# One block for the whole layer: buffers laid over those of other stages, weights split in the last batch, first feed-forward tiles beside the last merge chunk

## The chip, the core and the metric

The kernel runs on one core of a Trainium2 chip. The metric is the device time of one launch in microseconds (us). Five engines have instruction streams of their own and meet only at semaphores: TensorE (PE), VectorE (DVE), ScalarE (ACT), GpSimd (POOL) and SyncE (SP), which here only starts transfers. A PE instruction of the trace is a matmul (PE) or the load of its stationary operand (PEld).

## The reference

One transformer layer on 4 sequences of 1024 tokens, width 512, 16 heads of 32, feed-forward width 2048, all in float32:

```python
q = layernorm(x) @ wq.T + bq;  k = ctx @ wk.T + bk;  v = ctx @ wv.T + bv
x = x + tanh(g_x) * (softmax(q k.T / sqrt(32)) v @ wo.T + bo)
h = round8(layernorm(x) @ w1 + b1)                # round8: multiples of 1/256
h = piecewise_linear_gelu(h)                      # 33 breakpoints on [-4, 4]
x = x + tanh(g_f) * round8(h @ w2 + b2)
```

## The kernel before, in words

Every float32 product that needs full accuracy is made of three matmuls: ACT writes a rounded high part of each operand, DVE or POOL the difference (the low part), and PE adds hi x hi, hi x lo and lo x hi (`split3`). Weights are split on the core as well.

There are four stages, in three `Block`s with a barrier between blocks.

*Projection* (`project_pass`, block 1): 8 chunks of 512 tokens. Each chunk makes 12 tiles of 12 matmuls in 3 PSUM banks (`pj`): 4 of keys, 4 of values with the transposes of the normalised x between them, 4 of queries. ACT adds the bias for the high part (`high`, L437), DVE makes the low part (`low`, L506) and by that frees the bank. Before the first chunk SP loads the key weights and the first context chunk as one transfer of 1 MB each (L341, L342), then value weights, x, biases and query weights; ACT splits all three weights (`w_high`, L424) before it reads a tile.

*Attention* (`attend_pass`, same block): a batch has 8 halves (4 groups of 4 heads, two halves of 512 queries), each of 8 steps of 128 keys. PE takes steps in pairs: 8 score tiles (`scores`, L811, a ring of 3 banks) mixed with 8 tiles of the next half's maxima (`scores_for_max`, L225), then probabilities times V of two steps (`weigh_v`, L825), and in three of four pairs the sum of probabilities with a matrix of ones (`weigh_ones`, L845). ACT takes the exponentials (`exps`, L739), DVE the maxima (L232), POOL adds probabilities of several steps, so that the ones need fewer matmuls (`add_pair`, L702, L706). The last pair of the last half is summed by PE straight from the probabilities (L833). DVE and POOL then normalise (`spread`, `invert`, `gather`, `normalise`), and SP stores oT.

*Merge* (`merge_pass`, block 2): 16 chunks of 256 tokens. PE projects the attention output in two groups of 12 matmuls (`project`, L1174) and transposes the normalised rows of the chunk before (8 small matmuls, L1189). DVE adds the residual (L1130), takes moments, makes the low part of the chunk after next (`o_low`, L1117) and normalises (L1148). POOL computes 1/sigma (L1050, L1052), adds the bias to the next x (`add_bias`, L1044) and makes the low part of a sixteenth of the 8 MB of feed-forward weights (L1056); ACT makes that share's high part (L1101), squares for a bound on the norms (L1092), the copy of the transposes (L1080) and the high part of the chunk after next (L1070). SP loads oT, x and a share, and stores x2 and xnT. In the order of each engine a step's work stands as DVE: residual, moments, `o_low` of n+2, normalise n; ACT: squares of n-1, copy of n-1, `o_high` of n+2, share n; POOL: 1/sigma of n, bias of n+1, share n.

*Feed-forward* (`feed_pass`, block 3): 128 tiles, each `first` (12 matmuls into one of 4 banks, L1567), a chain on DVE, ACT and POOL for the piecewise-linear function, and `second` (8 matmuls, L1583; 12 in a wider version). Before it PE sums the squares of w1 (64 matmuls of one column, L1605), DVE checks a bound, and each engine reads the count and branches to the 8- or 12-matmul program (`branch`, L1298). `first` runs 4 tiles ahead of `second`.

## Time and profile before

| | us |
|---|---|
| median of 3 runs | 1942.29 |
| lowest, highest | 1941.71, 1948.43 |
| the profiled execution | 1942.26 |
| its span, first to last instruction | 1940.5 |
| PE busy | 1851.9 (95%) |
| DVE, ACT, POOL busy | 1467.4, 1065.4, 1110.3 |

PE is busy 95% of the span. The times of the table are whole executions; "span" leaves 1.8 us outside of the first and last instruction. A matmul of 512 columns issues each 0.23 us at the full clock, while its row shows about 0.40 us, because matmuls overlap in the pipeline; durations of groups of matmuls are therefore read from start to start, or from the chain of waits, which gives the time of a group as a whole.

### The profile page before, as it was taken

What the parts mean: (1) busy time and instruction counts of PE and PEld (TensorE: products, weight loads), DVE (VectorE), ACT (ScalarE), POOL (GpSimd) and SP (SyncE); (2) the same over time, 40 slices, a digit from 0 to 9 for tenths busy, and PEclk for the clock granted to TensorE, in tenths of its full rate; (3) what the DMA queues carried; (4) which work ended last, traced back from release to release, by engine and by line L of the source; (5) the groups of instructions that cost most, each with busy time, mean ns of one, the idle gap of its engine ahead of it and who ended that gap; (6) DMA issues with size and microseconds to landing.
All of it is one profiled execution on the core that took longest, in us unless ns stands there. A gap on an engine that the chain in (4) does not pass through costs nothing. (4 is left out here: it accounts for less than half of the span.)

```text
span 1940.5 us, 26922 instructions
## 1 busy us (share of the span) xinstructions
PE 1851.9 (95%) x9290; PEld 1235.0 (64%) x9290; DVE 1467.4 (76%) x2499; ACT 1065.4 (55%) x1878; POOL 1110.3 (57%) x434
## 2 busy tenths in 40 slices
PE   7999997999999999999999996886999999999997
PEld 5888884555455455555545534665888888888886
DVE  6445665788888888888888825985888888888976
ACT  3223223666666666666666663555655655655654
POOL 1000003899999899998999994982333433333332
PEclk9999999999999999999999998997999999999999
DMA  7568549343233343443330007992010220210210
GB/s 265 210 222 242 203 156 232 60 88 74 65 71 66 83 89 88 88 88 82 88 83 18 12 12 235 347 309 84 1 66 2 65 65 1 65 65 0 66 44 23
DMA packets 120024, 200.07 MB, mean 103 GB/s; under 512 B 10966, under 2 KB 43734, under 8 KB 119894
## 3 DMA queue, kind: packets, MB, share of 16 engines
q1 hardware_dynamic: 119900, 198.58, 35.4%
q8 instruction: 58, 0.95, 0.2%
q14 instruction: 66, 0.54, 0.1%
HBM read 122.43 MB, written 75.50 MB: 102 GB/s over the span
## 5 line engine op out<-in xcount | busy, mean ns | idle before, releaser
L232 DVE TENSOR_REDUCE att_mx<-att_sm 128x1 f32<-128x512 f32 x1024 | 626.4, 681 | 154.1 <-PE att_sm L225 154.1
L739 ACT ACTIVATE att_probs<-att_st 128x512 f32<-128x512 f32 x1024 | 522.2, 604 | 278.4 <-PE att_st L811 275.2
L706 POOL TENSOR_TENSOR att_psum<-att_probs 128x2048 f32<-128x2048 f32 x95 | 434.9, 4578 | 125.7 <-ACT att_probs L739 125.7
L225 PE MATMUL att_sm<-att_ks,att_qs 96*128 96x512 f32 x1024 | 431.6, 423 | 11.2 <-DMA att_qs<-att_m_rows 10.2
L1413 POOL TENSOR_TENSOR ffn_a<-ffn_a,ffn_v 128x512 f32<-128x512 f32 x128 | 219.2, 1713 | 385.6 <-DVE ffn_v L1434 385.6
L811 PE MATMUL att_st<-att_qs,att_ks 98*128 98x512 f32 x1024 | 391.0, 403 | 2.2 <-ACT att_probs L739 1.8
L225 PEld LDWEIGHTS att_sm<-att_ks,att_qs 96*128 96x128 f32 x1024 | 193.2, 189 | 193.4 <-issue 87.2
L702 POOL TENSOR_TENSOR att_psum<-att_psum,att_probs 128x2048 f32<-128x2048 f32 x64 | 294.0, 4594 | 9.5 <-POOL att_psum L702 0.5
L825 PE MATMUL att_o<-att_probs,att_vg 128*32 128x512 f32 x2048 | 245.7, 597 | 0.0
L811 PEld LDWEIGHTS att_st<-att_qs,att_ks 98*128 98x128 f32 x1024 | 191.5, 190 | 73.4 <-ACT att_probs L739 31.6
L1356 ACT ACTIVATE ffn_g<-ffn_v,ffn_lower_bias 128x512 f32<-128x512 f32 x128 | 92.8, 725 | 234.7 <-DVE ffn_v L1434 234.7
L1567 PE MATMUL ffn_h<-ffn_x_hi,wf_hi 128*128 128x512 f32 x512 | 205.3, 401 | 4.3 <-DVE ffn_x_lo L1488 4.3
L1583 PE MATMUL ffn_acc<-wf_lo,ffn_y 128*128 128x512 f32 x512 | 203.1, 397 | 0.0
L1583 PE MATMUL ffn_acc<-wf_hi,ffn_y 128*128 128x512 f32 x512 | 202.4, 395 | 0.0
L1567 PE MATMUL ffn_h<-ffn_x_lo,wf_hi 128*128 128x512 f32 x512 | 202.2, 395 | 0.0
L1567 PE MATMUL ffn_h<-ffn_x_hi,wf_lo 128*128 128x512 f32 x512 | 201.7, 394 | 0.0
L1444 DVE TENSOR_TENSOR ffn_g<-ffn_g 128x512 f32<-128x512 f32 x128 | 103.9, 812 | 67.2 <-ACT ffn_g L1357 65.8
L415 POOL TENSOR_TENSOR prj_rstd<-prj_mv,prj_eps_half 128x4 f32<-128x4 f32 x8 | 1.6, 200 | 248.8 <-DVE prj_mv L489 248.8
L825 PEld LDWEIGHTS att_o<-att_probs,att_vg 128*32 128x32 f32 x2048 | 56.5, 109 | 122.7 <-ACT att_probs L739 64.2
L1567 PEld LDWEIGHTS ffn_h<-ffn_x_hi,wf_hi 128*128 128x128 f32 x512 | 97.2, 190 | 27.0 <-DVE ffn_x_lo L1488 4.3
L1567 PEld LDWEIGHTS ffn_h<-ffn_x_lo,wf_hi 128*128 128x128 f32 x512 | 96.7, 189 | 25.0
L1583 PEld LDWEIGHTS ffn_acc<-wf_lo,ffn_y 128*128 128x128 f32 x512 | 96.2, 188 | 23.5
(136 smaller groups left out, 2757.1 us busy)
## 6 DMA issues: line engine op xcount, KB each, us to landing
att_qs<-q_hi SPq DMA_DIRECT2D x64, 256.0 KB, 9.6
att_ks<-k_hi SPq DMA_DIRECT2D x32, 512.0 KB, 9.6
prj_ct<-in_ctxT SPq DMA_DIRECT2D x8, 1024.0 KB, 9.3
prj_xt<-in_x SPq DMA_DIRECT2D x8, 1024.0 KB, 11.8
k_hi<-prj_kh SPq DMA_DIRECT2D x8, 1024.0 KB, 4.7
k_lo<-prj_kl SPq DMA_DIRECT2D x8, 1024.0 KB, 6.8
v<-prj_vt SPq DMA_DIRECT2D x8, 1024.0 KB, 4.4
att_qs<-q_lo SPq DMA_DIRECT2D x32, 256.0 KB, 8.0
```

What stands on the lines that cost most here:

```text
L225: nc.tensor.matmul(self.sm_ps[i % RING][:], self.qs[g][0:STACK, half, j, st * P:(st + 1) * P], self.ks[g][0:STACK, j, th * NT:(th + 1) * N ...
L232: nc.vector.tensor_reduce(self.mx2[h % 2][:, i // SB, i % SB:i % SB + 1], self.sm_ps[i % RING][:], AX_X, ALU.max).then_inc(self.sm_read, 1)
L702: nc.gpsimd.tensor_tensor(total[:], total[:], probs[:, step % PS], ALU.add).then_inc(sum_done, 1)
L706: nc.gpsimd.tensor_tensor(total[:], probs[:, e % PS], probs[:, e % PS + 1], ALU.add).then_inc(sum_done, 1)
L739: nc.scalar.activation(probs[:, s % PS, j], st_ps[(GH * s + j) % SCORES % RING][:], ACT.Exp, scale=SCALE).then_inc(exp_done, 1)
L811: nc.tensor.matmul(st_ps[i % RING][:], ks[g][0:MROWS, j, kt * P:(kt + 1) * P], qs[g][0:MROWS, half, j], start=True, stop=True).then_inc(st ...
L825: mm = nc.tensor.matmul(o_ps[j * DH:(j + 1) * DH], vg[g][:, kt, j * DH:(j + 1) * DH], probs[:, s % PS, j], start=(kt == 0), stop=(kt == KT ...
L1356: nc.scalar.activation(g0[:, s % 2], v[:, s % 2], ACT.Gelu, bias=lower_bias[:])
L1413: nc.gpsimd.tensor_tensor(a[:, b], a[:, b], v[:, b], ALU.subtract).then_inc(f_done, 1)
L1444: nc.vector.tensor_tensor(g1[:, b], g1[:, b], g0[:, b], ALU.subtract).then_inc(d_done, 1)
L1567: mm = nc.tensor.matmul(h_ps[s % HB][:], lhsT, rhs, start=(j == 0), stop=(j == len(products) - 1))
L1583: mm = nc.tensor.matmul(acc[t][:], lhsT, rhs, start=(f == 0 and j == 0), stop=(f == KF - 1 and j == len(products) - 1))
```

## The change

Everything stands in one block, without barriers between the stages. To make room, buffers get a side of the memory and are laid over buffers whose stage is over. With that:

- *Start.* Key weights and the first context chunk come in 4 pieces of 256 KB each, in turn, and are split piece by piece; PE takes the first two key tiles together, piece by piece (`first_chunk`). The query weights are split behind the first key tiles. The two gates are loaded here, and 5 instead of 3 small transfers are waited for. The first chunk has its own order of value tiles and transposes.
- *Last batch.* w1 (4 MB) is loaded when the first group of heads is done; ACT makes its high part in 16 pieces, one in each of the steps 36 to 51, and the high part of `wo` in steps 54 to 57, of two merge chunks at 58 and 60 (`early_highs`). DVE makes the low parts at step 63, ahead of the last `spread` (`early_lows`). The last three pairs of steps are summed straight from the probabilities (`weigh_bare`); POOL no longer adds them.
- *Merge.* Only w2 is split here, in shares half as large (128x512). x has three buffers instead of two, is turned into x2 in place, and its load waits for the store of x2 three chunks earlier. The split of oT is in place. POOL's order is now bias of n+1, share n, 1/sigma of n. The squares of w1 and their sum lie within the stage.
- *Feed-forward.* The first x chunk is loaded and split within the merge. PE runs `first` of tiles 0 and 1 before the transposes of chunk 15, tile 2 behind them.

The rows below are instructions in the order of an engine; names are buffers, and what stands in brackets are the semaphores waited for. PE at the end of the last batch, before (the last two pairs, the remaining four scores, and the merge's first matmul):

```order
L811 MATMUL att_st<-att_qs,att_ks 128x512 [waits att_exp_done] x4
L825 MATMUL att_o<-att_probs,att_vg 32x512 [waits att_exp_done]
L825 MATMUL att_o<-att_probs,att_vg 32x512 x3
L825 MATMUL att_o<-att_probs,att_vg 32x512 [waits att_exp_done]
L825 MATMUL att_o<-att_probs,att_vg 32x512 x3
L845 MATMUL att_den<-att_psum,att_ones 32x512 [waits att_sum_done]
L845 MATMUL att_den<-att_psum,att_ones 32x512 x3
L833 MATMUL att_den<-att_probs,att_ones 32x512 x8
L1618 UNCONDITIONAL_BRANCH
L1160 UNCONDITIONAL_BRANCH [waits barrier_Pool_Activation_PE_DVE_SP_release]
L1174 MATMUL mrg_po<-mrg_wo_hi,mrg_o_hi 128x512 [waits mrg_o_lo_done,mrg_wo_lo_done,mrg_consts]
```

and now (L945 is `weigh_bare`, L908 the scores, L922 `weigh_v`, L1465 the merge's `project`, which writes into banks that were attention's):

```order
L908 MATMUL att_st<-att_qs,att_ks 128x512 [waits att_exp_done] x4
L945 MATMUL att_den<-att_probs,att_ones 32x512 [waits att_exp_done]
L945 MATMUL att_den<-att_probs,att_ones 32x512 x7
L922 MATMUL att_o<-att_probs,att_vg 32x512 [waits att_exp_done]
L922 MATMUL att_o<-att_probs,att_vg 32x512 x3
L922 MATMUL att_o<-att_probs,att_vg 32x512 [waits att_exp_done]
L922 MATMUL att_o<-att_probs,att_vg 32x512 x3
L1449 UNCONDITIONAL_BRANCH
L1465 MATMUL att_sm<-mrg_wo_hi,mrg_o_hi 128x512 [waits att_sm_read,mrg_wo_lo_done,mrg_o_lo_done]
```

The barrier and the wait for POOL's sums are gone, and 8 matmuls on probabilities stand in each of the last three pairs instead of in one. POOL in one merge step, before:

```order
L1050 TENSOR_TENSOR mrg_rstd<-mrg_mv,mrg_consts_t 128x2 [waits mrg_aggr_done]
L1052 TENSOR_TENSOR mrg_rstd<-mrg_rstd,mrg_consts_t 128x2 [waits mrg_rstd_done]
L1044 TENSOR_TENSOR mrg_xt<-mrg_xt,mrg_bo_all 128x512 [waits mrg_x_in0]
L1044 TENSOR_TENSOR mrg_xt<-mrg_xt,mrg_bo_all 128x512
L1056 TENSOR_TENSOR wf_lo<-mrg_raw,wf_hi 128x1024 [waits mrg_share_hi]
```

and now (L1158 is the bias, L1324 the share, L1328 and L1330 are 1/sigma):

```order
L1158 TENSOR_TENSOR mrg_xt<-mrg_xt,mrg_gb 128x512 [waits mrg_x_in0,mrg_po_done]
L1158 TENSOR_TENSOR mrg_xt<-mrg_xt,mrg_gb 128x512
L1324 TENSOR_TENSOR mrg_w_lo<-mrg_w_raw,mrg_w_hi 128x512 [waits mrg_share_hi]
L1328 TENSOR_TENSOR mrg_rstd<-mrg_mv,mrg_consts_t 128x2 [waits mrg_aggr_done,mrg_consts]
L1330 TENSOR_TENSOR mrg_rstd<-mrg_rstd,mrg_consts_t 128x2 [waits mrg_rstd_done]
```

The 1/sigma of a chunk has moved behind the bias of the next one, and so behind the arrival of the next x. SP in one merge step now (the loads of oT and x, the stores of x2, named x, and xnT, and a weight share):

```order
L1298 DMA x<-mrg_xt 128x2x512 [waits mrg_x2_done]
L1133 DMA mrg_o_lo<-oT 128x4x256 [waits att_o_stored0,mrg_po_done]
L1294 DMA xnT<-mrg_xT 128x4x256 [waits mrg_xT_done]
L1128 DMA mrg_xt<-in_x 128x2x512 [waits mrg_xn_done,mrg_x2_stored2]
L1136 DMA mrg_w_raw<-in_wff 128x512 [waits mrg_share_hi]
```

The load of x now stands fourth, behind the store of xnT; before it stood second, right behind the store of x2.

The core of the diff:

```diff
@@ project_pass, SP
-            sp.dma_start(w_raw[1], weights(wkT)).then_inc(w_in[1], DMA)
-            sp.dma_start(ct[:, 0], c_v[0]).then_inc(c_in[0], DMA)
+            for k in range(KD):
+                sp.dma_start(w_raw[1][:, k], weights(wkT)[:, k]).then_inc(wk_in[k], DMA)
+                sp.dma_start(ct[:, 0, k], c_v[0][:, k]).then_inc(c0_in[k], DMA)
@@ project_pass, ACT
-            w_high(1)
-            c_high(0, 0)
             w_high(2)
-            w_high(0)
-            act.wait_ge(b_in, 3 * DMA)
+            act.wait_ge(b_in, 5 * DMA)
+            chunk(0, 0, True, first=True)
...
+                if first:
+                    w_high(0)
@@ attend_pass, PE
+            if b == LAST and 2 * q == BARE - 2:
+                weigh_ones(b, q)
+            if b == LAST and BARE <= s - 2 < BSTEPS:
+                weigh_bare(b, s // 2 - 1)
@@ attend_pass, ACT and DVE
+            if b == LAST:
+                mg.early_highs(act, s)
...
+            if b == LAST:
+                mg.early_lows(dve, s)
@@ Merge
+    def early_highs(self, act, s):
+        i = s - self.HIGHS_AT
+        if 0 <= i < 4 * KD:
...
+            nc.scalar.activation(self.w1_hi[:, k, cols], self.w1_raw[:, k, cols], ACT.Copy).then_inc(self.w1_hi_done, 1)
...
+    def early_lows(self, dve, s):
+        if s != self.LOWS_AT:
+            return
+        dve.wait_ge(self.wo_hi_done, KD)
+        nc.vector.tensor_tensor(self.wo_lo[:], self.wo_raw[:], words(self.wo_hi[:]), ALU.subtract).then_inc(self.wo_lo_done, 1)
+        self.o_low(dve, 0)
...
+        for i in range(4 * KD):
...
+            nc.vector.tensor_tensor(self.w1_lo[:, k, cols], self.w1_raw[:, k, cols], words(self.w1_hi[:, k, cols]),
+                                    ALU.subtract).then_inc(self.w1_lo_done, 1)
+        self.o_low(dve, 1)
@@ merge_pass, SP
+            if n >= 1 and n + 2 < NCH:
+                sp.wait_ge(mg.x2_stored[(n - 1) % XB], DMA * ((n - 1) // XB + 1))
+                sp.wait_ge(mg.xn_done, TT * n)
+                mg.load_x(sp, n + 2)
@@ merge_pass, POOL
+        for n in range(NCH):
+            pool.wait_ge(mg.po_done, TT * n + 1)
+            if n + 1 < NCH:
+                mg.add_bias(pool, n + 1)
+            pool.wait_ge(mg.share_hi, n + 1)
...
+            pool.wait_ge(mg.aggr_done, TT * n + TT)
@@ feed_pass, PE
+        pe.wait_ge(mg.x2_done, mg.TT * (mg.NCH - 1))
+        first(0, 0)
+        first(0, 1)
+        last_transposes(pe)
+        pe.wait_ge(mg.xT_done, mg.TB * (mg.NCH - 1))
+        first(0, 2)
+        pe.wait_ge(checked, 7)
...
+        nc.tensor.matmul(acc[1][0:1, 0:1], held[:], ones[:], start=True, stop=True).then_inc(counted, 1)
+        first(0, 3)
+        branch(pe, program)
@@ layer
+        mg.place(att)
+        fd = Feed(nc, ctx, mg, b2)
+        attend_pass(nc, lead, att, mg, block, inputs_read, store_rest, oT)
+        ends = merge_pass(nc, lead, mg, fd, block)
+        feed_pass(nc, lead, mg, fd, block, *ends, out)
```

## Rows read from the trace of the kernel before

**Rows 1.** The page's 40 slices: PE busy and DMA busy, in tenths.

```profile
PE   7999997999999999999999996886999999999997
DMA  7568549343233343443330007992010220210210
```

**Rows 2.** Timeline 0 to 26: start, duration, engine, line, tiles, idle before.

```profile
9.04 2.19 ACT L429 ACTIVATE prj_c_hi<-prj_ct 128x512 fp32r<-128x512 f32 x4 [0.51 <-DMA prj_ct<-in_ctxT]
9.70 2.50 DVE L478 TENSOR_TENSOR prj_c_lo<-prj_ct,prj_c_hi 128x512 fp32r<-128x512 f32 x4 [0.20 <-ACT prj_c_hi L429]
...
24.39 0.50 PE L556 MATMUL prj_pj<-prj_c_hi,prj_w_hi 128*128 128x512 f32 x1 [1.96 <-DVE prj_kl L506]
```

**Rows 3.** DMA issues: tiles, count, KB each, median us to landing.

```profile
prj_bv_all<-in_bv SPq DMA_DIRECT2D x1, 256.0 KB, 10.4
```

**Rows 4.** Waits, 950 to 1130: who for whom, us in total, times, longest.

```profile
ACT att_probs L739 <- PE att_st L811: 56.5, 27, 2.8
```

**Rows 5.** Timeline, end of attention and start of the merge.

```profile
1149.95 0.96 PE L811 MATMUL att_st<-att_qs,att_ks 98*128 98x512 f32 x3
...
1155.38 0.96 PE L811 MATMUL att_st<-att_qs,att_ks 98*128 98x512 f32 x3
...
1161.67 0.96 PE L811 MATMUL att_st<-att_qs,att_ks 98*128 98x512 f32 x3
1162.20 2.06 ACT L739 ACTIVATE att_probs<-att_st 128x512 f32<-128x512 f32 x4 [2.26 <-PE att_st L811]
...
1165.20 1.04 PE L845 MATMUL att_den<-att_psum,att_ones 128*32 128x512 f32 x8
...
1166.06 1.90 PE L833 MATMUL att_den<-att_probs,att_ones 128*32 128x512 f32 x16
...
1183.31 0.77 PE L1174 MATMUL mrg_po<-mrg_wo_hi,mrg_o_hi 128*128 128x512 f32 x1 [15.35 <-DVE mrg_wo_lo L1154]
```

**Rows 6.** Timeline of PE: first matmul of the merge's second chunk.

```profile
1190.62 0.50 PE L1174 MATMUL mrg_po<-mrg_wo_hi,mrg_o_hi 128*128 128x512 f32 x1
```

**Rows 7.** Timeline of a merge step, 1227 to 1238, engine by engine.

```profile
1227.49 1.50 DVE L1148 TENSOR_SCALAR mrg_xn<-mrg_x,mrg_mv,mrg_rstd 128x512 f32<-128x512 f32 x1
...
1233.77 2.93 DVE L1148 TENSOR_SCALAR mrg_xn<-mrg_x,mrg_mv,mrg_rstd 128x512 f32<-128x512 f32 x2
...
1227.24 1.46 POOL L1044 TENSOR_TENSOR mrg_xt<-mrg_xt,mrg_bo_all 128x512 f32<-128x512 f32 x1
1228.66 2.57 POOL L1056 TENSOR_TENSOR wf_lo<-mrg_raw,wf_hi 128x1024 f32 x1
1231.91 0.20 POOL L1050 TENSOR_TENSOR mrg_rstd<-mrg_mv,mrg_consts_t 128x2 f32<-128x2 f32 x1 [0.68 <-DVE mrg_mv L1139]
1232.19 0.71 POOL L1052 TENSOR_TENSOR mrg_rstd<-mrg_rstd,mrg_consts_t 128x2 f32<-128x2 f32 x1
...
1229.04 1.09 PE L1189 MATMUL mrg_tp<-mrg_ident,mrg_xn 128*128 128x128 f32 x8 [0.93 <-DVE mrg_xn L1148]
...
1231.80 0.51 SPq L1011 DMA_DIRECT2D xnT<-mrg_xT  x1
```

**Rows 8.** Groups by line over the span; DMA issues of the merge.

```profile
L496 DVE TENSOR_SCALAR prj_xn<-prj_xt,prj_mv,prj_rstd 128x512 f32<-128x512 f32 x32 | 15.3, 541 | 2.1 <-POOL prj_rstd L417 1.7
...
mrg_raw<-in_wff SPq DMA_DIRECT2D x9, 512.0 KB, 6.9
...
x<-mrg_x SPq DMA_DIRECT2D x8, 512.0 KB, 4.1
mrg_xt<-in_x SPq DMA_DIRECT2D x8, 512.0 KB, 5.5
```

**Rows 9.** Timeline of the merge's end; then the chain that ended last.

```profile
1304.39 0.40 PE L1174 MATMUL mrg_po<-mrg_wo_lo,mrg_o_hi 128*128 128x512 f32 x1
...
1329.04 5.01 PE ffn_h L1567 x12
...
1347.44 2.80 PE ffn_h L1567 x12
```

1921 lines of the change are left out of this document (1031 added, 890 removed).

## The prediction

> **What bounds the kernel now.** I read the page's 40 slices first: where is PE not at 9? In the first slice, in the four from 1213 us on (0.6, 0.8, 0.8, 0.6) and nowhere else of note [rows 1]. So the change can win only at three places, the start, the stretch around the merge, and the two seams of the merge; attention and the 128 feed-forward tiles are PE's own time. Then the timelines of these places.
>
> Start: ACT has the context at 9.04, after the key weights; PE resumes at 24.39 with its fourth tile, after a stop of 1.96 for a bank whose readers stood behind the splits of all weights [rows 2].
>
> End of attention to merge: PE's last work starts at 1166.06 and lasts 1.90, to 1167.96; the merge's first matmul comes at 1183.31, after 15.35 idle [rows 5]. Its first 24 matmuls last until about 1190.5 [rows 6], 7.2 us, where 24 at full clock take 5.6: 12 matmuls take 2.80 in the steady part [rows 9].
>
> Merge: from 1190.5 to the end of the last projection, 1304.39 + 0.23 = 1304.6, are 114.1 us for 15 chunks, 7.6 each. PE's own work is 24 matmuls of 0.233 and the transposes, 5.6 + 0.95 = 6.55 (1.09 in [rows 7], of which some overlaps). DMA is at 9 in tenths there too [rows 1]. PE waits 0.93 for xn each time [rows 7].
>
> Merge to feed-forward: 1304.6 to the end of the first tile, 1329.04 + 5.01 = 1334.05 [rows 9], are 29.4 us, of which one tile at full clock is 2.8. So 26.6 us are lost at this seam, the largest single item.
>
> **The start.** The bytes are the same, so the last piece lands where the 2 MB did, at 9.04; the first pair of pieces (0.5 MB) should land three quarters of the stream earlier, near 5. A split of a piece costs 0.55 on ACT (2.19 for 4) and 0.63 behind it on DVE (2.50 for 4) [rows 2]. PE starts at about 6.3 and has the last piece at 9.04 + 2 x 0.55 + 0.7 = 10.9; six matmuls of each piece at half clock take 2.6 us (12 took 5.01), so tiles 0 and 1 are done at about 13 and tile 2 at 16. Tile 3 needs a freed bank: ACT must see the small transfers, whose slowest took 10.4 from an issue at 6.3 [rows 3]; now two are added and they are issued some 3 us later, behind the same bytes, so about 17 to 18, and the bank is free 1.4 us on. Tile 3 starts at about 18.7 instead of 24.39; I take off 0.4 for DVE's new order. Result **-5.3**, bounds -7 (small transfers land with x) and +1 (they queue behind the query weights, and no tile starts earlier than now).
>
> The Trainium skill, page "DMA: Bandwidth & Descriptors", section "Bandwidth", says to batch transfers to 1 MiB or more for three quarters of the peak, which speaks against pieces of 256 KB. An estimate from its table, with the rate of its 64 KB row, would put the last piece near 17 instead of 9 and the gain at zero. In this trace the small transfers do not stand alone, others are in flight beside them.
>
> **The last batch.** Low parts on DVE: it idles there, since the maxima end ten steps earlier. High parts of w1: 16 copies of 0.55 on ACT, whose pause per pair of steps is 56.5 / 27 = 2.1 [rows 4]. Eight of them fall behind the second step of a pair, in that pause, and cost nothing. Eight fall between two steps, where PE's eighth score waits for a bank: at most 8 x 0.55 = 4.4, at least 0. I take the middle, **+2.5**, and 5 as the upper bound for hand-overs. Two of the copies of wo fall so in the tail, +1.1.
>
> Tail: a pair of steps without a sum took 1155.38 - 1149.95 = 5.43 [rows 5]. A sum from POOL's buffer costs PE 1.04, one from the probabilities 1.90, V for two steps as much. Now: 5.43 + 1.04 + 1.90 = 8.37, then 5.43 + 1.90 = 7.33, so the last four scores start at 1149.95 + 15.7 = 1165.65; their exponentials end 2.6 later (1161.67 to 1162.20 + 2.06), then 1.90 and 1.9 for V: 1172.05, with ACT's 1.1 more 1173.15. PE goes on at once, since weights, oT and x are there: the DVE's row of low parts starts near 1154 and takes about 15 (24 pieces of 0.63), in front of a denominator that is ready at 1170. The first projection ends at 1173.15 + 0.1 + 5.6 = 1178.9 at full clock instead of 1190.5: **-11.6**. Bounds -13 and -8 (clock falls, or DVE is 3 late).
>
> **The merge.** Here POOL's new order matters. 1/sigma of n+1 stands behind the bias of n+2, which needs x of n+2, whose transfer is issued fourth in SP's step n, behind the store of xnT of n-1. So there is a loop over two chunks, from the end of xn of n-1: to SP's store of xnT 1231.80 - 1228.99 = 2.8, and 0.5 to the next issue; landing 5.5 [rows 8]; bias 2 x 1.46 = 2.9; share, half of 2.57, 1.3; 1/sigma 1.1 (1231.91 to 1232.90 and a hand-over); xn. Alone, xn takes 0.54 a tile (prj_xn) [rows 8]; beside POOL it takes 1.5 [rows 7]. POOL is then waiting for x, so 1.1 for two. Sum 15.2, with 0.2 of hand-overs 15.4 for two chunks: **7.7 a chunk, as before**. PE would need 6.55, DVE and ACT no more than 6.3.
>
> The Trainium skill, page "SBUF — State Buffer", section "Who interferes with whom", says that VectorE in its two-port mode and GpSimd lock each other out for a whole instruction; by it xn beside a bias would cost 1.8 more, 9.6 us over the merge, if POOL were not waiting. The two durations above agree with the rule, and which holds here hangs on where x lands.
>
> The first x are loaded earlier, so chunks start fast. With S1 the end of the second projection: transposes 6.6 later; x of chunk 4 issued 2.6 after that; xn of 3 at S1 + 6.6 + 2.6 + 5.5 + 2.9 + 1.3 + 1.1 + 1.1 = 21.1; xn of 13 five loops later, 98.1; last projection ends 6.55 on, 104.7. With the 5.6 of the second projection 110.3 against 114.1: **-3.8**. Bounds by the landing: 4.1, the shortest row of the stage, gives 14.0 a loop and -12.2; 6.9, the share's, gives 16.8 and +4.6. If PE alone decides: 15 x 6.55 = 98.3, -15.8. The 64 matmuls of one column hide in PE's waits.
>
> **Into the feed-forward.** xn of 14 comes at about S1 + 106 (no oT is loaded any more), 1.3 after the last projection; then its transposes, 1.0; tiles 0 and 1; the last transposes, 1.0, whose xn is ready in 5.5 of the 6.6; tiles 2 and 3. The first y: xn of 15, squares, table load, GELU, difference, slope, value, branch, rounding come to about 17.3 after xn of 14, and PE wants it at 16.4 to 16.6, so 0.9. Lost 4.2 instead of 26.6: **-22.4**. Bounds -24 and -18.
>
> **Sum.** -5.3 + 2.5 - 11.6 - 3.8 - 22.4 = -40.6. Against the profiled execution, 1942.26: 1901.7, say **1902 us**. It stands at the median of the runs, 1942.29, so nothing is added. The ends together are about 1883 and 1923.
>
> **Rivals.**
> - *The merge is PE's.* x lands early enough (below 3.4 after its issue, or POOL catches up by the stores getting faster): merge -15.8 instead of -3.8, last wait gone: 1889. For it: fewer bytes a chunk (2.36 MB instead of 2.62); against: DMA at 9 all through. 22%.
> - *x lands later.* Three transfers stand before it in a burst. At 8 us a loop is 17.9, 2.5 x 5.5 = 14 more: 1915. For it: the shares' 6.9. 15%.
> - *The overlap doesn't come.* The first tiles run early, but then count, branch and first y keep PE waiting: a chain of 17 us which the old seam hid in its idle time. If it takes 14 longer, PE stands between tiles 3 and 4: 1916. For it: five engines must pass the branch; against: in the old seam PE went on without a stop from tile 1 to 4. 9%.
> - *Slower than before.* The loop of x is all of it: place, POOL's wait for x; price, half of each us of landing on each chunk. The gain of 40.6 is eaten when 5.5 loops are 7.4 longer, a landing of 12.9; at 14 us the kernel takes 1949. The value transfer's 10.4 at the start shows that the queue can do it. 3%.
>
> **Chances.** Forecast 50% (its own range 1895 to 1909), the others as said, 1% for what I don't see. About 0.5%, 9.7 us, is what can be told from no change. Faster by more, below 1932.6: 0.95; within 0.02; slower 0.03. The range for 8 in 10: 1887 to 1916.
>
> **What would show it.** Profile after: first PE matmul near 6, fourth tile near 18.7 (if at 22, the small transfers). In the last batch PE's waits for ACT in steps 36 to 51 grow by 2 to 3 us. PE passes from attention to merge with less than 0.5 idle and no fall of the clock. POOL's idle time before the bias is put down to the transfer of x, and xn of two tiles takes 1.1; if POOL never waits for x and the step is 6.6, the loop is wrong and the first rival holds. PE's idle time from the last projection to the second feed-forward product is below 3. A merge step above 8.2, or PE standing more than 5 us at the branch, makes the prediction wrong.

## The result, and the profile after

The changed kernel takes **1924.94 us** (median of 4 runs, 1921.39 to 1927.52) against 1944.82 in the same rounds: a ratio of 0.990, with a 95% interval of 0.9887 to 0.9913. It is faster, by 20 us, where 40.6 were forecast. The profiled execution has a span of 1919.6 against 1940.5, 20.9 less, and the account below is made between these two.

The first look is at the page after. PE and DMA, 40 slices of 48 us each:

```profile
PE   7999997999999999999999999779999999999997
...
DMA  7658549333333444343332224884010110110110
```

The hole around the merge [rows 1] has shrunk from four slices to two, but it is still there, and DMA fell from 9 to 8 in it: less was moved in each microsecond, not more. So the merge waits for something that is neither PE's work nor the transfers' rate. The stage boundaries, read from PE's timelines (start or end of the instruction named), put a number on it:

| Boundary | before | after | moved by | the stage before it, against the forecast |
|---|---|---|---|---|
| end of the projections | 306.47 | 301.88 | -4.6 | -4.6 (-5.3) |
| 65th score product of batch 0 | 369.8 | 368.5 | -1.3 | +3.3 (0) |
| 897th score product, in the last batch | 1060.4 | 1059.1 | -1.3 | 0 (0) |
| 961st score product | 1113.5 | 1114.3 | +0.8 | +2.1 (+2.5) |
| end of the merge's first projection | 1190.64 | 1179.88 | -10.8 | -11.6 (-11.6) |
| end of its last projection | 1304.79 | 1307.76 | +3.0 | **+13.7 (-3.8)** |
| first second feed-forward product | 1345.40 | 1324.61 | -20.8 | -23.8 (-22.4) |
| end of the last one | 1928.93 | 1908.12 | -20.8 | 0 (0) |

Of the 19.8 us that are missing, 17.5 lie in the merge, 3.3 at the seam from projection to attention and 0.7 in the start; the others are 1.8 better than said. Now the places themselves.

**Start.** Timeline from 6 to 22: start, duration, engine, line, operation, tiles, and idle time with what ended it.

```profile
6.02 0.77 PE L641 MATMUL prj_pj<-prj_c_hi,prj_w_hi 128*128 128x512 f32 x1 [6.02 <-DVE prj_c_lo L498]
...
13.22 2.19 ACT L437 ACTIVATE prj_w_hi<-prj_qh 128x512 fp32r<-128x512 f32 x4 [2.07 <-DMA prj_qh<-in_wvT]
...
19.69 1.84 ACT L450 ACTIVATE prj_kh<-prj_pj,prj_bqk 128x512 fp32r<-128x512 f32 x3 [4.28 <-DMA att_gates<-in_g_f]
...
21.30 0.79 PE L599 MATMUL prj_pj<-prj_c_hi,prj_w_hi 128*128 128x512 f32 x1 [4.20 <-DVE prj_kl L526]
```

PE starts where it was to start, 6.02 for 6.3, though the last of the eight pieces lands at 10.50 and not at the forecast's 9.04. Then PE stands 4.20 before the fourth tile: ACT waits 4.28 for the last of the five small transfers, a gate of 0.5 KB, issued behind the value weights and x; it took 10.5 us to land. Behind this stop the fourth tile runs at a granted clock of 0.63 and takes 4.3 us, where 12 matmuls take 2.7 to 2.8 at the full one.

**Seam of projection and attention.** PE's waits for the row maxima, before and then after (what waited for what, us, times, longest):

```profile
PE att_sm L225 <- DMA att_qs<-att_m_rows: 10.2, 1, 10.2
```

```profile
PE att_sm L230 <- DMA att_qs<-att_m_rows: 13.4, 1, 13.4
```

**End of attention.** PE goes from attention into the merge without a gap, and at full clock from the first matmul on [rows 5]:

```profile
1172.29 1.90 PE L922 MATMUL att_o<-att_probs,att_vg 128*32 128x512 f32 x16
1174.12 0.50 PE L1465 MATMUL att_sm<-mrg_wo_hi,mrg_o_hi 128*128 128x512 f32 x1
```

**Merge.** Some of the longest waits between 1180 and 1308; the second fence is from the list of SP's queue:

```profile
POOL mrg_xt L1158 <- DMA mrg_xt<-in_x: 40.9, 13, 7.7
DVE mrg_xn L1427 <- POOL mrg_rstd L1330: 28.4, 13, 4.7
...
PE att_st L1446 <- DVE mrg_xn L1427: 21.6, 7, 3.7
```

```profile
SPq L1311 <- PE att_o L1475: 8.3, 1, 8.3
```

This is the loop that the forecast described, read from its end: PE waits for xn, xn for 1/sigma, and POOL, which makes 1/sigma, waits for x. One turn of it shows its terms. Here are SP, POOL and DVE from the end of xn of chunk 5 to xn of chunk 7; the load in it is x of chunk 8, whose bias stands ahead of the 1/sigma of chunk 7:

```profile
1227.72 0.54 DVE L1427 TENSOR_SCALAR mrg_xn<-mrg_xt,mrg_mv,mrg_rstd 128x512 f32<-128x512 f32 x1
...
1230.78 0.73 SPq L1294 DMA_DIRECT2D xnT<-mrg_xT  x1
...
1231.60 0.64 SPq L1128 DMA_DIRECT2D mrg_xt<-in_x  x1
...
1238.30 2.51 POOL L1158 TENSOR_TENSOR mrg_xt<-mrg_xt,mrg_gb 128x512 f32<-128x512 f32 x2 [1.66 <-DMA mrg_xt<-in_x]
...
1240.76 1.29 POOL L1324 TENSOR_TENSOR mrg_w_lo<-mrg_w_raw,mrg_w_hi 128x512 fp32r<-128x512 f32 x1
...
1241.25 1.88 DVE L1206 TENSOR_TENSOR mrg_o_lo<-mrg_o_lo,mrg_o_hi 128x1024 fp32r<-128x1024 f32 x1 [0.61 <-ACT mrg_o_hi L1200]
...
1241.99 1.19 POOL L1328 TENSOR_TENSOR mrg_rstd<-mrg_mv,mrg_consts_t 128x2 f32<-128x2 f32 x1
...
1243.26 0.71 POOL L1330 TENSOR_TENSOR mrg_rstd<-mrg_rstd,mrg_consts_t 128x2 f32<-128x2 f32 x1
...
1244.11 1.00 DVE L1427 TENSOR_SCALAR mrg_xn<-mrg_xt,mrg_mv,mrg_rstd 128x512 f32<-128x512 f32 x2 [0.90 <-POOL mrg_rstd L1330]
```

Store of xnT 2.5 after xn (forecast 2.8), x 0.8 later (0.5), landing 6.7 (5.5), bias 2.5 (2.9), share 1.2 (1.3), 1/sigma 2.0 (1.1), hand-over 0.1, xn 1.0 (1.1): 16.8 for two chunks, where 15.4 was said. Two terms were too small. The landing is one, and it was within the bounds. The other is 1/sigma, whose first operation takes 1.19 here and 0.20 before [rows 7], while DVE works on the low part of o; that one was not seen. In the turns of the even chunks 1/sigma takes 0.20 again, and it is the bias that stands beside the low part of o and takes 3.5 instead of 2.5: POOL loses about 1 us to it in every turn.

**The clock inside the merge** is something the forecast left out. First PE's row of the timeline, then the view by windows from 1240 to 1246, whose columns are stretch, length, busy time and count of PE, PEld, DVE, ACT and POOL, granted clock, DMA share, GB/s:

```profile
1238.77 1.79 PE L1475 MATMUL att_o<-mrg_ones_bf,mrg_squares_w 128*128 128x1 bf16 x64
```

```profile
1240.00:1246.00 6.00, 6.00 (x34) 4.84 (x32) 3.57 (x9) 2.67 (x6) 3.89 (x4) 0.50 0.61 170
```

PE had stood 2.95 for xn, then made eight transposes and the 64 products of one column, and the projection behind them ran at half the clock (1.2 GHz) for 6 us: 0.43 from matmul to matmul, not 0.23. Its 24 matmuls took 8.6 us instead of 5.7. Neither the wait alone nor the products alone explain it: behind waits of 3.25, 3.36 and 3.60 in the same merge the projection took 5.7 to 5.8, and experiment 9 has the same products without a fall.

### The profile page after: what moved, and what is told of

The parts are those of the page before. It is cut to its first block, busy times and chain, and to the rows that moved or that the text cites. A ratio compares the mean times of both kernels' runs of the same rounds, so it can differ in the third digit from the quotient of the medians.

```text
span 1919.6 us, 26582 instructions
## 1 busy us (share of the span) xinstructions
PE 1852.7 (97%) x9314; PEld 1235.7 (64%) x9314; DVE 1458.1 (76%) x2510; ACT 1070.4 (56%) x1895; POOL 1080.3 (56%) x429
## 4 chain that ended last, share of the span: by engine, by line
PE 88%; DMA 4%; SPq 2%; ACT 2%; POOL 2%; issue 1%; DVE 1%; DVEq 0%; POOLq 0%; ACTq 0%
PE att_sm L230 14%; PE prj_pj L599 12%; PE att_st L908 12%; PE att_o L922 12%; PE att_st L1764 9%; PE att_sm L1764 9%; PE att_den L935 4%; PE att_den L1784 3%; PE att_st L1784 3%; PE att_sm L1784 3%; PE att_o L1784 3%; DMA mrg_xt<-in_x 2%; ACT att_probs L832 1%; PE att_sm L1465 1%; PE prj_tp L613 1%
## 5 line engine op out<-in xcount | busy, mean ns | idle before, releaser
L230 PE MATMUL att_sm<-att_ks,att_qs 96*128 96x512 f32 x1024 | 431.4, 423 | 14.5 <-DMA att_qs<-att_m_rows 13.4
L908 PE MATMUL att_st<-att_qs,att_ks 98*128 98x512 f32 x1024 | 392.4, 405 | 4.3 <-ACT att_probs L832 3.8
L792 POOL TENSOR_TENSOR att_psum<-att_psum,att_probs 128x2048 f32<-128x2048 f32 x62 | 285.2, 4600 | 9.2 <-POOL att_psum L792 0.5
L922 PE MATMUL att_o<-att_probs,att_vg 128*32 128x512 f32 x2048 | 245.4, 597 | 0.0
L908 PEld LDWEIGHTS att_st<-att_qs,att_ks 98*128 98x128 f32 x1024 | 191.3, 190 | 77.9 <-ACT att_probs L832 35.9
L1570 ACT ACTIVATE ffn_g<-ffn_v,mrg_lower_bias 128x512 f32<-128x512 f32 x128 | 92.8, 725 | 226.1 <-DVE ffn_v L1634 223.1
L922 PEld LDWEIGHTS att_o<-att_probs,att_vg 128*32 128x32 f32 x2048 | 56.9, 109 | 124.0 <-ACT att_probs L832 64.2
L1764 PE MATMUL att_st<-ffn_x_hi,mrg_w_hi 128*128 128x512 f32 x256 | 101.3, 396 | 0.0
L1764 PE MATMUL att_sm<-ffn_x_hi,mrg_w_hi 128*128 128x512 f32 x256 | 101.3, 396 | 0.0
L1764 PE MATMUL att_sm<-ffn_x_hi,mrg_w_lo 128*128 128x512 f32 x256 | 101.2, 395 | 0.0
L1764 PE MATMUL att_st<-ffn_x_lo,mrg_w_hi 128*128 128x512 f32 x256 | 101.2, 395 | 0.0
L1764 PE MATMUL att_st<-ffn_x_hi,mrg_w_lo 128*128 128x512 f32 x256 | 101.1, 395 | 0.0
L1764 PE MATMUL att_sm<-ffn_x_lo,mrg_w_hi 128*128 128x512 f32 x256 | 101.1, 395 | 0.0
L935 PE MATMUL att_den<-att_psum,att_ones 128*32 128x512 f32 x752 | 98.6, 596 | 0.0
L1585 ACT ACTIVATE ffn_y<-ffn_g,mrg_lower_bias 128x512 fp32r<-128x512 f32 x128 | 92.8, 725 | 4.2
## 6 DMA issues: line engine op xcount, KB each, us to landing
att_ks<-k_lo SPq DMA_DIRECT2D x16, 512.0 KB, 14.5
```

The lines of the kernel that those rows point to most:

```text
L230: nc.tensor.matmul(self.sm_ps[i % RING][:], self.qs[g][0:STACK, half, j, st * P:(st + 1) * P], self.ks[g][0:STACK, j, th * NT:(th + 1) * N ...
L792: nc.gpsimd.tensor_tensor(total[:], total[:], probs[:, step % PS], ALU.add).then_inc(sum_done, 1)
L908: nc.tensor.matmul(st_ps[i % RING][:], ks[g][0:MROWS, j, kt * P:(kt + 1) * P], qs[g][0:MROWS, half, j], start=True, stop=True).then_inc(st ...
L922: mm = nc.tensor.matmul(o_ps[j * DH:(j + 1) * DH], vg[g][:, kt, j * DH:(j + 1) * DH], probs[:, s % PS, j], start=(kt == 0), stop=(kt == KT ...
L935: mm = nc.tensor.matmul(den_ps[j * DH:(j + 1) * DH], ones[:], psum[buffer(e)][:, j], start=first, stop=last)
L1764: mm = nc.tensor.matmul(h_ps[s % HB][:], lhsT, rhs, start=(j == 0), stop=(j == len(products) - 1))
```

## The experiments

Twelve kernels ran, in three sets of four. "Before" is timed in each set (1945.35, 1945.53 and 1945.07), so ratios to it compare across sets; the changed kernel unedited stands in the third. "Merge" is always from the end of the first to the end of the last projection, 127.9 us in the changed kernel and 114.2 before.

**1. 1/sigma ahead of the bias.**

```diff
-            if n + 1 < NCH:
-                mg.add_bias(pool, n + 1)
-            pool.wait_ge(mg.share_hi, n + 1)
-            ... share's low part
             ... 1/sigma of n
+            if n + 1 < NCH:
+                mg.add_bias(pool, n + 1)
+            pool.wait_ge(mg.share_hi, n + 1)
+            ... share's low part
```

> GpSimd computes 1/sigma of chunk n ahead of the bias of n+1 and of the share's low part; nothing else differs from the changed kernel. Theory (loop): xn of a chunk waits for 1/sigma, 1/sigma stands behind a bias that waits for x, and x is issued only after the store of the xnT before it; this loop, 17.1 us for two chunks where 15.4 were forecast, sets the merge. With 1/sigma ahead of the bias the loop is cut: from the end of the first to the end of the last projection about 105 us instead of 127.9 (PE's own 98.3, and about 6 for the weights' norms and the falls of the clock), no two-chunk alternation in the steps, time about 1902 (20 to 25 less than the changed kernel). Rival A (DMA): the stage is bound by the transfers themselves, whose share is 0.81; then x stays late, the bias waits as before, and the merge stays above 120 us, time 1918 or more. Rival B (order of GpSimd): the bias of n+1 now comes behind 1/sigma, and VectorE waits for it before x2 of n+1; step 7.6 to 8, merge 114 to 120, time 1911 to 1917.

Measured: 1914.72 us, ratio 0.9834 (0.9811 to 0.9857), merge 119.8. POOL never waits for x any more and the alternation is gone, so the loop was real. But most steps settle at 7.4 to 7.8, not at PE's 6.5, and three take 10.6 to 11.3. DVE and POOL in two of these steps, from the timeline:

```profile
1257.91 3.27 POOL L1158 TENSOR_TENSOR mrg_xt<-mrg_xt,mrg_gb 128x512 f32<-128x512 f32 x2
...
1258.53 2.93 DVE L1427 TENSOR_SCALAR mrg_xn<-mrg_xt,mrg_mv,mrg_rstd 128x512 f32<-128x512 f32 x2
...
1265.45 3.27 POOL L1158 TENSOR_TENSOR mrg_xt<-mrg_xt,mrg_gb 128x512 f32<-128x512 f32 x2
...
1266.07 2.93 DVE L1427 TENSOR_SCALAR mrg_xn<-mrg_xt,mrg_mv,mrg_rstd 128x512 f32<-128x512 f32 x2
```

xn and bias now run side by side, and each holds the other up: xn 2.93 instead of 1.00, the bias 3.27 instead of 2.5. The time is in rival B's range, but by another cause, since DVE does not wait for the bias. DVE's row (x2 1.40, statistics 1.27, aggregation 0.3, 0.6 for ACT, low part 1.2, xn 2.9) is the step. One wait was taken away, and the next lay 1 us a chunk behind it (8.5 to 7.5).

The same row set the step of the kernel before, which the forecast did not read in it (it gave DVE no more than 6.3). There xn takes 2.93 beside the bias too [rows 7], and in twelve steps of its merge DVE is busy 82.9 of 92.2 us and waits for ACT's high part for most of the rest:

```profile
1205.05:1297.24 92.19, 80.28 (x384) 63.10 (x384) 82.88 (x121) 51.76 (x96) 82.97 (x61) 1.00 1.01 336
```

**2. x at the top of SP's step.**

```diff
         for n in range(NCH):
+            if n >= 1 and n + 2 < NCH:
+                ... waits for the buffer
+                mg.load_x(sp, n + 2)
             sp.wait_ge(mg.x2_done, TT * (n + 1))
             ... store of x2, load of oT, store of xnT
-            if n >= 1 and n + 2 < NCH: ... mg.load_x(sp, n + 2)
```

> SyncE issues the load of x of chunk n+2 at the top of step n, as soon as xn of n-1 is done, ahead of the store of x2, the load of oT and the store of xnT; GpSimd's order is that of the changed kernel. Theory (loop): issue comes 3.1 us earlier (0.2 instead of 3.3 after xn) and fewer bytes stand ahead, so the landing falls from 6.6 to 4 to 5; the loop falls from 17.1 to about 12 to 13 us for two chunks, below PE's 13.1: merge 103 to 110 us instead of 127.9, time 1902 to 1907. Rival A (DMA): the bytes are what counts, x lands as late as before behind what it has pushed back, merge above 120. Rival C (the loop is right, but the landing is the queue's depth and not the burst ahead): 6.6 stays, loop 14.0, merge about 110 to 114, time 1908 to 1911.

Measured: 1912.15 us, 0.9827 (0.9804 to 0.985), merge 118.5, which is in the range of none of the three theories; most steps take 6.3 to 7.5, but one 15.2 at the norms and four 8.2 to 10.7. Median landing of x over 1195 to 1280 is 5.2, where the changed kernel has 6.8 over its merge:

```profile
mrg_xt<-in_x SPq DMA_DIRECT2D x11, 512.0 KB, 5.2
```

The loop is shortened here by other means than in 1, with much the same gain: POOL still waits for x, but 16.1 us in 9 waits instead of 40.9 in 13. The two edits touch different engines and meet only in this loop (10 and 13 us below 1924.94). The forecast gain of some 20 did not come: PE fell to half clock behind the norms, in the step that took 15.2, and xn ran beside the bias again (0.99 a tile on average).

**3. The norms in step 5.**

```diff
-    SQUARES_AT, NORMS_AT = 2, 7
+    SQUARES_AT, NORMS_AT = 1, 5
```

> The squares of the first weights are made in steps 1 to 4 instead of 2 to 5, and their 64 one-column products stand in step 5 instead of 7; the eighth share's wait for them on SyncE then finds them done. Theory: at step 7 of the changed kernel SyncE stood 8.3 us on that wait, and the x of chunk 9 was issued 5.7 us after xn of 6 where 3.3 is usual; that, and the half clock of the projection behind the products, make the loop from xn of 7 to xn of 9 20.4 us instead of 17.3. With the wait gone 2 to 4 us come back: time 1921 to 1923, no two-chunk loop above 18.5. Rival: SyncE's wait cost nothing, since x would have been late anyway; the products and the half clock cost the same in step 5: no change, 1924 to 1926.

Measured: 1920.95 us, 0.9878 (0.9859 to 0.9897), merge 127.1. SP's wait of 8.3 is gone from its list, and the long step moved from the eighth (14.1) to the sixth (14.5). The time is the theory's rather than its rival's, but it can't be told from the unedited kernel's (0.9889, experiment 9). What speaks against the theory is the trace: no turn was to be above 18.5, and the one from xn of 5 to xn of 7 takes 20.5, behind a projection of 8.4 us at half clock. In the changed kernel SP's wait does lengthen one turn (xn of 6 to xn of 8 takes 20.7; in it x is issued 5.7 after xn and lands in 8.1), but the merge as a whole, 127.1 for 127.9, is no shorter without it than runs scatter (experiment 9).

**4. All three.**

> The three edits together: 1/sigma ahead of the bias, load of x at the top of SyncE's step, norms of the weights in step 5. Theory: after the first edit PE decides, so the second adds nothing, and the third only removes the wait of SyncE: merge 100 to 104 us, time 1898 to 1902, that is the one of the first edit or up to 3 us below it. Rival A (DMA): merge above 115 whatever the order. Rival B: if the bias decides after the first edit, the earlier x helps it, and the pair gains more than the first alone, by 4 us or more.

Measured: 1912.63 us, 0.983 (0.9812 to 0.9849), merge 116.5. With 1 in place the other two are worth 2 us, within the noise of the times. The theory's 100 to 104 for the merge was missed, and 116.5 is what rival A said, but not for its reason: POOL never waits for x here, xn takes 2.9 in most steps, and 7 keeps every transfer and is at 103.4. DVE beside POOL was what bound it.

**5. Start of before** (one transfer each for key weights and context, all their splits in that order, tiles one after the other).

```diff
-            for k in range(KD):
-                sp.dma_start(w_raw[1][:, k], ...); sp.dma_start(ct[:, 0, k], ...)
+            sp.dma_start(w_raw[1], weights(wkT)).then_inc(wk_in[0], DMA)
+            sp.dma_start(ct[:, 0], c_v[0]).then_inc(c0_in[0], DMA)
...
-                for k in range(KD):
-                    ... products of piece k for key tiles 0 and 1
-                keys(0, range(2, KD))
+                keys(0, range(KD))
```

> The changed kernel with the start of before: key weights and first context in one transfer each, all weights split ahead of the context, key tiles one after the other; the new order of values and transposes stays. New theory: the start's 4.6 us are given back for the most part at the seam from projection to attention, where the row maxima's transfer stands in the queue behind the loads of the next groups: PE stood 13.4 us there instead of 10.2, and the score 64 steps later was only 1.3 us ahead. So projection ends about 4.5 later than in the changed kernel, PE's wait for the maxima falls to about 10, and the time is 1 to 2 above the changed kernel, 1926 to 1927. Rival (my forecast): the start is worth its full 4.6 to 5.3: 1929.5 to 1930.5.

Measured: 1921.76 us, 0.9877 (0.986 to 0.9893): not slower than the changed kernel. Both theories miss. PE starts at 12.59 instead of 6.02, and yet the projections end at 301.43 (301.88). The start in pieces is worth nothing. With it PE begins 6.6 earlier, stands for the small transfers, makes the fourth tile from 21.30 on at a lowered clock and reaches the fifth at 25.62; without it PE makes the same tiles without a stop and at full clock, the fourth from 22.58, the fifth from 25.30. The wait at the seam is 12.7, 2.5 longer than before the change, although the pieces are gone. The projections still end 5 us earlier than before here, so this run leaves their earlier end as a cause. The others speak against it: from the end of the projections to the 65th score product pass 65.9 to 67.2 us in all eleven kernels with this order of loads, whether they end at 298.8 or at 303.5; before it was 63.4.

**6. The copies of w1's high part two behind each even step.**

```diff
-        i = s - self.HIGHS_AT
-        if 0 <= i < 4 * KD:
+        for i in (s - self.HIGHS_AT, s - self.HIGHS_AT + 1) if s % 2 == 0 and 0 <= s - self.HIGHS_AT < 4 * KD else ():
```

> The 16 copies of the first weights' high parts on ScalarE stand two behind each even step from 36 to 50 instead of one behind each step from 36 to 51; all else as in the changed kernel. Theory: between the two steps of a pair a copy holds up the exponentials and PE's next score, behind the pair it falls into ScalarE's pause of 1.1 to 2.8 us; the stretch from the 15th to the 16th of the last batch's pieces, 55.2 us against 53.1 of every earlier one, falls back to 53.1 to 53.6, time 1.5 to 2 below the changed kernel, 1923. Rival: the pause is used up by two copies (1.2 us) wherever they stand, or the stretch is long for another cause (VectorE, the transfers of the weights): it stays at 55, no change.

Measured: 1919.45 us, 0.9867 (0.985 to 0.9883). The stretch from the 897th to the 961st score product, of this kernel and then of the changed one:

```profile
1060.70:1113.80 53.10, 53.07 (x304) 27.05 (x304) 43.43 (x82) 39.93 (x79) 48.37 (x12) 1.00 0.22 83
```

```profile
1059.10:1114.30 55.20, 54.31 (x304) 26.70 (x304) 43.50 (x82) 39.17 (x78) 48.29 (x12) 1.00 0.21 80
```

ACT does as much in both (39.9 and 39.2), and the 2.1 us are gone: 53.10, as in every earlier batch. The copies between the two steps of a pair were the cost, those behind it were free. The last four copies fall behind the 961st product: the 16 products from there on take 14.4 us in the changed kernel and 13.6 both before and here, so that the copies cost 2.9 us in all.

**7. Bias of n+2 behind xn of n**, on top of 4.

```diff
+            if n == 0:
+                mg.add_bias(pool, 1)
             ... 1/sigma of n
-            if n + 1 < NCH:
-                mg.add_bias(pool, n + 1)
+            pool.wait_ge(mg.xn_done, TT * n + TT)
+            if n + 2 < NCH:
+                mg.add_bias(pool, n + 2)
             ... share's low part
```

> The kernel with the three edits (1/sigma first, x at the top, norms early), and GpSimd's bias moved once more: in step n, after xn of n is done, it adds the bias of n+2, so that GpSimd does nothing while VectorE makes xn. Theory (mutual hold-up of VectorE's xn and GpSimd): in the kernel with 1/sigma first, xn of two tiles took 2.93 us beside the bias where it takes 1.0 alone, and VectorE's row of 1.4 + 1.3 + 0.4 + 0.6 + 1.2 + 2.9 gave the step of 7.6. Alone, the row is 5.9, and the step is what PE (6.4) or the transfers (2.36 MB at 336 GB/s, 7.0 us) need: merge 104 to 110 us instead of 116.5, time 1902 to 1906. Rival (bound by the transfers as soon as the loop is gone): 7.4 to 7.6 stays as step though xn is short, 1911 to 1913. Rival (bias comes late): x2 of n+2 waits for the bias, since x lands late; VectorE idles there, no gain.

Measured: **1899.14 us**, 0.9765 (0.9748 to 0.9781), merge 103.4; the steps are 6.3 to 7.2 but for the first, of 5.4, and one of 8.5 at the norms. DVE and POOL of one step:

```profile
1263.66 1.00 DVE L1430 TENSOR_SCALAR mrg_xn<-mrg_xt,mrg_mv,mrg_rstd 128x512 f32<-128x512 f32 x2 [0.98 <-POOL mrg_rstd L1327]
...
1264.75 2.54 POOL L1158 TENSOR_TENSOR mrg_xt<-mrg_xt,mrg_gb 128x512 f32<-128x512 f32 x2 [1.22 <-DVE mrg_xn L1430]
```

The same work in the same number of instructions as in 4, only xn and bias never at once: 13 us less. The merge now, in the window of 1195 to 1285:

```profile
1195.00:1285.00 90.00, 86.33 (x477) 69.52 (x476) 69.84 (x133) 57.28 (x110) 73.04 (x65) 1.00 0.98 340
```

PE is busy 86.3 of 90, and the transfers at a share of 0.98; a chunk moves 2.36 MB, which at 340 GB/s is the 6.9 us of a step. DVE is busy 69.8, but with 7.5 of waits for ACT's high part and 11.4 for 1/sigma its row is full as well. Which of the three sets the step is not shown.

**8. No bias at all**, on top of 1: POOL's additions of the output bias are replaced by a count on the semaphore, and the sum lacks the bias.

```diff
-        for t in range(self.TT):
-            nc.gpsimd.tensor_tensor(xt[:, t], xt[:, t], self.gb[:], ALU.add).then_inc(self.xb_done, 1)
+        pool.sem_inc(self.xb_done, self.TT)
```

> The kernel with 1/sigma first, and GpSimd's additions of the output bias in the merge left out altogether (the bias is missing from the sum). Theory (mutual hold-up): xn of two tiles falls from 2.93 to about 1.0 except where the share's low part, 1.3 us, still stands beside it (then 1.5 to 2), and the step of 7.6 falls to 6.4 to 7.0: merge 108 to 112 us instead of 119.8, time 1904 to 1908. Rival (transfers): the step stays at 7.4 to 7.6 with VectorE idle before x2 or before the low part of o, time 1913 to 1915.

Measured: 1899.4 us, 0.9766 (0.975 to 0.9783), merge 104.0; most steps take 6.4 to 6.7, one 10.4. xn takes 0.91 a tile, still beside the share at times. Without the bias the merge is as short as in 7 (103.4), where the bias stays and only steps aside. So the hold-up was the cost, and little or nothing of it was POOL's own time; 7 stands on 4 and this one on 1, so that they can't be compared to the last microsecond. Five steps of this kernel:

```profile
1244.40:1277.40 33.00, 32.92 (x160) 26.28 (x160) 29.78 (x50) 21.04 (x42) 13.39 (x15) 1.00 1.03 359
```

PE is busy throughout and takes 6.6 us a chunk, and the transfers keep up.

**9. The changed kernel again.**

> The changed kernel once more, unedited, so that the three edits of this set are compared with it in the same rounds. All theories: 1921 to 1927, ratio to before 0.988 to 0.991, merge 125 to 131 us, PE's wait for the row maxima at the seam of projection and attention 11 to 13.5.

Measured: 1922.23 us, 0.9889 (0.9869 to 0.991), merge 127.6, seam 13.5. Here the eighth step is 9.2 and not 14.1, while others are longer. The products of one column follow an idle time of 0.81 here, where it was 2.95, and the same window of 1240 to 1246 has the full clock:

```profile
1240.00:1246.00 6.00, 6.00 (x77) 5.12 (x75) 3.22 (x9) 2.76 (x6) 5.48 (x5) 1.00 0.53 143
```

Five other projections take 6.4 to 7.5 instead, and in experiment 8 the one behind the products takes 7.4 after an idle time of only 0.45. So where the clock falls varies between executions; the 16 projections lose some 4.5 us by it in the one and some 5 in the other, and none in 7. The sum varies little (127.1 to 131.4 in the seven kernels that have this merge).

**10. Small transfers first.** The five small loads are issued ahead of the value weights and x.

```diff
+            ... bqk, bv_all and gates
             sp.dma_start(w_raw[2], weights(wvT)).then_inc(w_in[2], DMA)
             sp.dma_start(xt[:, 0], x_v[0]).then_inc(x_in[0], DMA)
-            ... bqk, bv_all and gates
```

> The five small transfers of the start (biases, gates) are issued ahead of the value weights and x instead of behind them. Theory: in the changed kernel the pieces bring nothing because ScalarE waits for all five, and the last landed at 19.67; the fourth tile started at 21.30 after 4.2 idle. Ahead of the weights they land by 13 to 14, PE goes on at 17.1, and the end of the projections comes 3 to 4 us earlier, 298 instead of 301.9. Rival (weights and x are next): value weights or x, now 3 us later, make PE wait instead; end of the projections within 1 us of the changed kernel. The seam behind it has given back part of every gain at the start so far, so the time is 0 to 4 below the unedited kernel.

Measured: 1921.21 us, 0.9878 (0.9861 to 0.9894). PE's fourth tile comes at 19.75, not at 17.1, since ACT now stands for the value weights and splits them first; the projections end at 298.76, 3.1 earlier, and the span is 2.6 shorter than that of 9. In the times of four runs each this can't be told from nothing; in the traces the two kernels with this edit end their projections at 298.8 and 299.8, the other eleven with the changed start or that of 5 at 301.4 to 303.5.

**11. Row maxima first.**

```diff
+        lead.put_rows(sp, 0, 1)
         lead.load_qk(sp, 0, 2)
         lead.load_v(sp, 0, 2)
-        lead.put_rows(sp, 0, 1)
```

> SyncE issues the second half's row maxima ahead of the loads of the third group's q, k and v; else the changed kernel. Theory: at the seam of projection and attention the maxima's four transfers stand behind about ten loads that are issued just ahead of them, and PE stands 13.4 us (10.2 before the change). Ahead of these loads the maxima land in 3 to 5 us after VectorE's turn at 317.9, PE's wait falls to 1 to 5, and the time is 8 to 12 below the unedited kernel, 1912 to 1917. Rival (queue already full of stores): 10 or more of the wait stay, 0 to 3 below. Rival (the loads are then late): the wait moves to the third group's scores, and nothing is gained.

Measured: 1918.44 us, 0.9849 (0.9826 to 0.9872), against 1922.23; the runs lie between 1911.5 and 1921.8, so the time is unclear. The trace lists one wait of half the length:

```profile
PE att_sm L230 <- DMA att_qs<-att_m_rows: 6.7, 1, 6.7
```

But it is not the same wait. The one of 13.4, which ended at 337.97 in the changed kernel, is gone, and this one ends a half later:

```profile
361.88 0.79 PE L230 MATMUL att_sm<-att_ks,att_qs 96*128 96x512 f32 x1 [6.70 <-DMA att_qs<-att_m_rows]
```

It is for the maxima of the third half, whose transfers are issued from 348.6 on behind the loads of the fourth group. So the loads of the third group, issued just ahead, made the whole of the first wait, and the second rival came half true: with them out of the way the wait moves on to the next half and is 6.7 there. From the end of the projections to the 65th score product pass 62.3 us instead of 67.0.

**12. All that the runs speak for** (7, 6, 10 and 11 together).

> All edits that the runs so far speak for: 1/sigma ahead of the bias, x at the top of SyncE's step, norms in step 5, bias of n+2 behind xn of n, copies of the first weights two behind each even step, small transfers first, row maxima first. If they add: 1899.1 (the first four) less 2 for the copies, 0 to 4 for the start, 8 to 12 for the maxima: 1883 to 1889. If the maxima's wait only moves: 1895 to 1898. The merge stays at 103 to 104 in either case.

Measured: **1887.26 us** (1886.29 to 1887.94), ratio 0.9702 (0.9685 to 0.9718), merge 102.8, the last batch's stretch 53.1, the wait for the maxima 6.5 (the moved one). It was forecast at 1883 to 1889, and beats both kernels, the changed one by 35 us. From its page:

```profile
PE   8999999899999999999999999999999999999997
```

## Why the prediction was wrong

The sign was right, and so were the places where time was won; the time was 23 us too low and outside the range, and the gain half of what was said. The text's own upper bounds (+1, +5, -8, +4.6, -18) add up to 1927 and not to 1923, but that is not what went wrong, since the merge alone lay 9 above its bound. By its own steps:

- **Start, -5.3.** Measured -4.6 at the end of the projections, but not by the mechanism. The first matmul came at 6.02 as said; the fourth tile at 21.30 where 18.7 was the forecast (the text named 22 as the sign of the small transfers, and that was it: the last landed at 19.67, not at 17 to 18). Experiment 5 shows that the pieces bring nothing, so that the nearly right sum was luck. The 4.6 come from elsewhere: 2.0 by the fifth tile (25.6 instead of 27.6; 25.3 in experiment 5), for which the new order of the splits is what is left, and the rest chunk by chunk, since one takes 34.6 and not 35.0 us (48 matmuls 10.9 instead of 11.0). Why the matmuls follow each other 1% faster I did not test.
- **Nothing between start and last batch.** Missed: +3.3 at the seam of projection and attention. The wait for the row maxima is 10.2 before, and 10.9 to 13.5 in all eleven kernels with the changed order of stages that keep these transfers behind the third group's loads. Experiment 11 shows that the loads ahead in the queue make this wait, and that 6.7 come back a half later once it is gone. Why the change makes it longer stays open. It is not the pieces of the start (experiment 5), and an earlier end of the projections does not lengthen it further (66.8 us to the 65th score product in experiment 10, where they end 3.1 earlier still, and 66.6 in the changed kernel).
- **Last batch, +2.5.** Measured +2.1 to the 961st score product and 0.8 behind it, where the last four copies fall: 2.9. Experiment 6 shows the mechanism, the copies between the steps of a pair.
- **Tail and handover, -11.6.** Measured -11.6: no idle, no half clock. Its parts were off both ways: the last scores came 1.4 later than said, of which 0.8 are the copies just named, and what follows them was 1.3 shorter. That these cancelled was luck.
- **The merge, -3.8.** This is the step that failed: +13.7. The mechanism was right. Waits, experiment 1 and experiment 2 all show the loop over two chunks through x. The size was wrong. The entry, to xn of chunk 3, took S1 + 25.9 instead of 21.1 and cost 4.8: x was issued 2.5 later than said and took 7.2 to land. The five turns to xn of chunk 13 took 89.5 us, 17.9 each instead of 15.4, that is 12.5; and 0.3 lie in the rest. Added up over the five turns, the landings are 34.3 instead of 27.5 (+6.8) and 1/sigma 9.9 instead of 5.5 (+4.4, the hold-up by DVE's low part of o). In one turn xnT is stored 3.1 later than in the others, since the projection at half clock stood before PE's transposes; the other terms are 1.8 shorter in sum. So two terms of the turn were sized too small, and one, PE's clock, was put at nothing. The sentence that the 64 matmuls of one column hide in PE's waits is refuted: their step is 8.5 where the others are 6.9 even without a fall (experiment 7), 14.1 and 15.2 with one (the changed kernel and experiment 2).
- **Into the feed-forward, -22.4.** Measured -23.8. PE's idle time from the last projection to the second product is 0.6 where 3 was the bound; count, branch and first y cost nothing.

The forecast gave +4.6 as its upper end for the merge, at the share's landing of 6.9. With this landing its turn is 16.8, what was measured in the turn above, but there a longer 1/sigma made up for shorter other terms. The second rival (x lands later, 1915) was the nearest. Its turn of 17.9 was met on average, with a landing of 6.9 and not the 8 that it supposed, and it lacked the entry. Its chance should have been the largest, since four transfers of half a megabyte are issued within 2 us, x the last of them, and at the 325 GB/s that the stage moved before the change their 2.1 MB last 6.5 us. The 5.5 was a median of transfers that did not stand behind such a burst. The first rival, a merge bound by PE at 6.55 a chunk, did not come in any kernel with the whole work (6.9 a chunk at best, experiments 7 and 12). It was not ruled out by the transfers: without the bias five steps took 6.6 each with PE always busy, at 359 GB/s (experiment 8).

The Trainium skill, page "SBUF — State Buffer", section "Who interferes with whom", says that a VectorE instruction in a two-port mode contends with GpSimd for a shared pair of ports, where whoever issues first blocks the other for its whole instruction, and that one with two inputs from SBUF contends with a GpSimd instruction that reads SBUF. The prediction weighed the first of the two and held that POOL would be waiting. That was so (xn 1.00). The second bears on POOL's 1/sigma: 0.20 alone, 1.19 beside the low part of o, which reads two tiles of SBUF, and it ends within 0.1 us of the low part (1243.18 and 1243.13). The trace agrees there. And once the loop was cut, xn beside the bias came to 2.93; experiments 7 and 8 show from both sides that the two hold each other up. In which mode xn ran, no run here shows.

## What to carry to other kernels

A loop through a transfer is priced with the landing that the transfer has in its own place in the queue: add up what is issued just ahead of it, over the stage's rate, and not the median of other stages. When a wait is taken away, ask at once what the freed instruction now runs beside; here two engines that held each other up ate more than half of what the cut loop had to give, until their work was put one after the other. Ask the same of the kernel that you start from: its step may be set by such a hold-up already. Small work on PE between two waits is not free, even where PE idles, and it costs most if the clock falls behind it. When an edit makes a wait shorter, look whether it is still the same wait: one that has moved looks like one that has shrunk.

## What the runs showed of the hardware

- VectorE and GpSimd held each other up pairwise: xn of two tiles (one input from SBUF) 1.00 alone and 2.93 beside additions of two SBUF tiles on GpSimd, and two such additions 3.27 instead of 2.51 (experiment 1 and the changed kernel). A GpSimd operation on 128x2 took 1.19 instead of 0.20 beside a VectorE subtraction of two SBUF tiles. VectorE's x2, with an input from PSUM, ran at 0.74 beside the same addition, as it does alone.
- After 2.95 us of idle time, eight transposes and 1.8 us of one-column products PE's granted clock was 0.50 for 6 us in the middle of a stage; after a wait of 3.69 and eight transposes alone it was 0.57 on average over 1294 to 1298. Behind waits of 3.25, 3.36 and 3.60 with the transposes it did not fall, nor behind the same products after a wait of 0.81 (experiment 9); after one of 0.45 it did (experiment 8, a projection of 7.4 us).
- The core's 16 DMA engines moved 340 GB/s at a share of 0.98 with loads and stores of 512 KB mixed, 348 at a share of 1.00 in experiment 12, and 359 at 1.03 over five steps of experiment 8.
- A transfer of 0.5 KB took 10.5 us from its issue behind the eight pieces, the value weights and x, and 6.6 behind the pieces alone.
